# The last row tile in three parts: a half and two quarters

## The edit

VectorE, ScalarE and the store handle the last tile in three parts of the columns: 0 to 1024, 1024 to 1536, 1536 to 2048. The stores of the three parts are issued by SyncE and no longer by GpSimd, and counted on a semaphore of their own. The second half of the last tile's `ffn` runs all 16 steps of one group of 512 columns, then all 16 of the other, and signals after each.

```diff
+        L = C - 1
+        PARTS = [(0, 1024), (1024, 1536), (1536, 2048)]
 # sync
-            for i in range(NU):
-                sync.wait_ge(o_st[(C - NU + i) % NU], ring(C - NU + i, NU))
+            for k, (lo, hi) in enumerate(PARTS):
+                sync.wait_ge(d_out, L + k + 1)
+                sync.dma_start(out=out_h[L * 128:C * 128, lo:hi],
+                               in_=ub[L % NU][:, lo:hi]).then_inc(o_last, 16)
+            for i in range(NU - 1):
+                sync.wait_ge(o_st[(L - NU + 1 + i) % NU], ring(L - NU + 1 + i, NU))
+            sync.wait_ge(o_last, 48)
 # scalar
-            silu(C - 1)
+            for k, (lo, hi) in enumerate(PARTS):
+                scalar.wait_ge(d_y, 2 * L + k + 1)
+                scalar.activation(out=y16[:, L % 2, lo:hi], in_=y16[:, L % 2, lo:hi],
+                                  func=ACT.Silu).then_inc(a_silu, 1)
 # vector
-            yhalf(C - 1, 1)
-            gate(C - 1)
+            for k, (lo, hi) in enumerate(PARTS):
+                if k >= 1:
+                    vector.wait_ge(p_ffn, 2 * L + k + 1)
+                    vector.scalar_tensor_tensor(out=y16[:, L % 2, lo:hi], in0=ffnps[:, lo:hi],
+                                                scalar=st(L, XS), in1=brep[:, lo:hi],
+                                                op0=ALU.mult, op1=ALU.add).then_inc(d_y, 1)
+                vector.wait_ge(a_silu, L + k + 1)
+                vector.wait_ge(d_s, C)
+                vector.tensor_mul(out=zs[:, L % 2, lo:hi], in0=zs[:, L % 2, lo:hi],
+                                  in1=y16[:, L % 2, lo:hi]).then_inc(d_sg, 1)
+                vector.wait_ge(d_sg, L + k + 1)
+                vector.tensor_add(out=ub[L % NU][:, lo:hi], in0=zs[:, L % 2, lo:hi],
+                                  in1=ub[L % NU][:, lo:hi]).then_inc(d_out, 1)
 # tensor
-                ffn(c, 1)
+                    ffn(c, 1)
+            tensor.wait_ge(d_y, 2 * (L - 1) + 2)
+            for og in (2, 3):
+                for t in range(NT):
+                    mm = tensor.matmul(ffnps[:, og * 512:(og + 1) * 512], xT[:, L % NX, t, :],
+                                       wT[:, t, og * 512:(og + 1) * 512],
+                                       start=(t == 0), stop=(t == NT - 1))
+                    if t == NT - 1:
+                        mm.then_inc(p_ffn, 1)
 # gpsimd
-            store(C - 1)
```

More of the change, by code:

```diff
@@ L104, in build @@
         o_st = [sem(f"o_st{i}") for i in range(NU)]
+        o_last = sem("o_last")
         d_cst = sem("d_cst")
```

## The computation

```python
xn = layernorm(x)                                   # x: (8, 4096, 2048) f32
s = butterfly(xn @ W_b_rank @ W_b_state) @ W_c_rank @ W_c_model + D_vec * xn
x_q = round(xn / x_scale)                           # int8 range, a scale for each row
w_q = round(weight / w_scale)                       # int8 range, a scale for each output
y = (x_q @ w_q.T) * x_scale * w_scale + bias        # 2048 x 2048 weight
out = x + s * silu(y)
```

## Baseline

| | |
|---|---|
| time, median of 3 runs | 623.61 us (623.17 to 624.56) |
| time of the profiled execution | 623.77 us |
| span of its slowest core (core 7) | 622.2 us |
| spans of the eight cores | 619.2 to 622.2 us |
| busy: TensorE / VectorE / ScalarE / GpSimd | 539.9 / 489.3 / 376.7 / 63.1 us |

### Its profile

The page is one execution under the profiler, slowest core; times in us unless marked ns, Lnnn a source line. Parts: engine busy times, 40 slices in busy tenths (PEclk is TensorE's granted clock), DMA queues, the critical chain, the costliest instruction groups (busy, mean ns, idle before and its releaser), DMA issues.

```text
span 622.2 us, 8623 instructions; the slowest of 8 cores (619.2 to 622.2 us)
## 1 busy us (share of the span) xinstructions
PE 539.9 (87%) x3008; PEld 263.6 (42%) x3008; DVE 489.3 (79%) x534; ACT 376.7 (61%) x334; POOL 63.1 (10%) x89
## 2 busy tenths in 40 slices
PE   0327384599999999999999999999999999999990
PEld 0126353444444444444444444444444444444440
DVE  0677887678888888888888888888888888888653
ACT  0277667766666666666666666666666666666321
POOL 3011110001111111111111111111111111101000
PEclk9985567699999999999999999999999999999996
DMA  8838596146556565556556565555555555533411
GB/s 233 249 135 166 190 282 241 68 89 172 174 173 172 170 170 170 169 170 170 170 169 171 170 183 173 175 176 173 177 174 173 177 172 176 170 101 103 102 67 69
DMA packets 80764, 102.41 MB, mean 165 GB/s; under 512 B 70290, under 2 KB 70354, under 8 KB 70482
## 3 DMA queue, kind: packets, MB, share of 16 engines
q1 hardware_dynamic: 71168, 50.34, 32.7%
q0 software_dynamic: 7136, 50.87, 22.6%
q10 hardware_dynamic: 2418, 0.66, 0.5%
HBM read 52.05 MB, written 33.55 MB: 138 GB/s over the span
## 4 chain that ended last, share of the span: by engine, by line
PE 83%; DVE 8%; DMA 3%; issue 3%; ACT 2%; DVEq 0%; ACTq 0%; POOLq 0%
PE ffnps L506 72%; PE zps L495 4%; DVE wstat L318 4%; PE zps L484 3%; DMA wcrS<-Wcr 3%; PE tps L472 2%; DVE stats L340 1%; DVE wq L329 1%; DVE wT L335 1%; PE ffnps L527 1%; DVE ub L397 0%; ACT zs L235 0%; ACT wq L195 0%; ACT wT L200 0%; DVE wbsB L309 0%
## 5 line engine op out<-in xcount | busy, mean ns | idle before, releaser
L506 PE MATMUL ffnps<-wT,xT 128*128 128x512 f16 x2048 | 456.4, 381 | 0.0
L506 PEld LDWEIGHTS ffnps<-wT,xT 128*128 128x128 f16 x2048 | 199.1, 98 | 239.6 <-issue 5.1
L235 ACT ACTIVATE zs<-zps,stats 128x1024 f16<-128x1024 f32 x64 | 67.8, 1111 | 165.8 <-PE zps L495 165.8
L376 DVE SCALAR_TENSOR_TENSOR y<-ffnps,stats,brep 128x1024 f16<-128x1024 f32 x64 | 82.0, 1281 | 21.3 <-PE ffnps L506 21.2
L340 DVE TENSOR_REDUCE stats<-q 128x1 f32<-128x2048 f32 x32 | 72.9, 2277 | 8.9 <-ACT q L213 8.9
L397 DVE TENSOR_TENSOR ub<-zs,ub 128x2048 f32<-128x2048 f16 x32 | 73.4, 2293 | 3.7 <-DVE zs L394 0.5
L241 ACT ACTIVATE y<-y 128x2048 f16<-128x2048 f16 x32 | 61.1, 1908 | 11.7 <-DVE y L376 11.7
L213 ACT ACTIVATE q<-ub,stats 128x2048 f32<-128x2048 f32 x32 | 64.2, 2005 | 3.0
L220 ACT ACTIVATE xn<-v,stats 128x2048 f16<-128x2048 f16 x32 | 63.6, 1987 | 0.0
L210 ACT ACTIVATE q<-ub 128x2048 f32<-128x2048 f32 x32 | 61.1, 1909 | 0.1
L472 PE MATMUL tps<-ident,wq 128*128 128x128 f16 x256 | 28.1, 298 | 36.9 <-DVE wq L329 36.7
(11 more groups left out here) (64 smaller groups left out, 204.2 us busy)
## 6 DMA issues: line engine op xcount, KB each, us to landing
ub<-u SPq DMA_DIRECT2D x32, 1024.0 KB, 7.1
out<-ub POOLq DMA_DIRECT2D x32, 1024.0 KB, 4.2
stg<-Wff POOLq DMA_DIRECT2D x16, 1024.0 KB, 10.5
wbrS<-Wbr ACTq DMA_DIRECT2D x1, 512.0 KB, 26.8
wcm<-Wcm POOLq DMA_DIRECT2D x2, 256.0 KB, 17.9
xT<-v SPq DMA_TRANSPOSE x32, 4.5
wbsA<-Wbs ACTq DMA_DIRECT2D x1, 64.0 KB, 11.8
wcrS<-Wcr ACTq DMA_DIRECT2D x1, 64.0 KB, 18.1
```

Source lines behind the costliest of these rows:

```text
L235: scalar.activation(out=zs[:, c % 2, h * 1024:(h + 1) * 1024], in_=zps[:, h * 1024:(h + 1) * 1024], func=ACT.Identity, scale=st(c, XS)).th ...
L376: vector.scalar_tensor_tensor(out=y16[:, c % 2, h * 1024:(h + 1) * 1024], in0=ffnps[:, h * 1024:(h + 1) * 1024], scalar=st(c, XS), in1=bre ...
L506: mm = tensor.matmul(ffnps[:, og * 512:(og + 1) * 512], xT[:, c % NX, t, :], wT[:, t, og * 512:(og + 1) * 512], start=(t == 0), stop=(t == ...
```

## Forecast, written ahead of the run

The prediction took the kernel's end, one chain after the last matmul, as the bound. Arithmetic (4.1 us) and store (1.2 to 3.2) summed to 5.3 to 7.3 us: 623.6 - 6.2 = 617.4 us, between 615.8 and 619.4.

## On the chip

The kernel now needs 1.2% less time.

The change made the kernel faster: the ratio to the time of before is 0.9875 (95% interval 0.9861 to 0.9888), which is 7.8 us of 623.48 (0.0125 x 623.48; 623.48 us is the median of six runs of before). The median after is 615.59 us (five runs, 615.14 to 617.40). A sixth run, in which one die showed a lower granted clock (0.88 to 0.92 on its cores, 0.94 to 0.98 on the others), took 654.81 us, and runs of that kind are left out of every time and ratio in this document. The profiled execution took 615.55 us with a span of 613.9 us, against 623.77 and 622.2 before.

A forecast was written before the change was run, and what follows sets the result against it.

The forecast's parts named there:

- a chain with nothing beside it: After TensorE's last matmul at 607.93 us: second half's scaling 1.29, Silu 1.92, product 1.24, sum 2.30 us, then the store, 6.56.
- The arithmetic: Last tile's scaling to sum, in parts: the last sum would end near 611.0 us instead of 615.1, 4.1 us gained.
- the new order of the matmuls: Last tile's second half, one column group after the other: same matmuls and as many weight loads, so nothing taken off.
- The named way to a slower end: Last 32 matmuls, following each other into one accumulator bank, could take twice 0.22 us: 7 us back, near 625; slower: 0.03.
- The store: Last store, 256 instead of 1024 KB, on SyncE's queue: 3.3 to 5.3 us to span's end against 6.56, 1.2 to 3.2 gained.

## Review

### Why the prediction was right about the chain and wrong about the last store

The forecast was a gain of 6.2 us, to 617.4 us (615.8 to 619.4). The measured gain is 7.8 us; the median, 615.59 us, lies 0.2 us under the range. The main cause of the outcome is that the end behind the last matmul shrank from 14.3 to 6.5 us on the median core, and those 7.8 us are the gain of the whole kernel. They split into 3.5 us of arithmetic (7.18 to 3.65 us from the last matmul to the last sum), 2.8 us for taking the last store from GpSimd's queue (moving that store alone, in the kernel before, took the stretch behind the last sum from 7.1 to 4.3 us), and 1.5 us for the smaller last transfer (with the parts' arithmetic, a whole store of 1024 KB left 4.3 us there, the parts 2.8). Taken in the other order the split is nearly the same: with the parts still stored by GpSimd the stretch was 5.8 us, so 1.3 us go to the size and 3.0 to the queue.

- **That the kernel is bound here by a chain with nothing beside it: right.** What was taken from that chain came back in the time.
- **The arithmetic, forecast at 4.1 us: 3.5 us, a little less.** The last quarter's four pieces (scaling, Silu, product, sum) took 0.74 + 0.63 + 0.42 + 0.69 = 2.48 us and not 2.2: a piece with a quarter of the columns takes more than a quarter of the time (product 1.24 us for 2048 columns, 0.69 for 1024, 0.42 for 512; an estimate from these three is 0.15 us for each piece and 0.27 for each 512 columns). And VectorE, in its fixed order, was busy with the first quarter 0.8 us past the last matmul, and not 0.4, for the same reason: that quarter held it 2.8 us (605.51 to 608.29), where the forecast had 2.5.
- **That the new order of the matmuls costs nothing: right.** The last 32 took 7.07 us in it, and as much when the two column groups alternated again. The named way to a slower end, a stall at one bank, did not come about. The order is even needed: with the groups alternating, the last sum ended 5.54 us behind the last matmul in place of 3.65.
- **The store, forecast at 1.2 to 3.2 us: 4.3 us, the step that failed.** It took the 6.56 us from the store's issue to the end of the span for the time of the transfer, and bounded a quarter's transfer by loads that take 7.1 us in mid-kernel traffic. But the store had landed 4.2 us after its issue; another 2.1 us went to GpSimd's DRAIN, the instruction that each engine executes in the program's closing step, which ran 6.35 us from the issue on and ended at 622.0 us. With SyncE issuing the store, GpSimd's drain ends early (609.0 us) and the end follows the landing. With the part stores put back on GpSimd, and nothing else, the kernel took 618.56 us, 3.0 us more. On the slowest cores the last quarter was then issued 0.5 us later behind the sum (0.56 us against 0.07), landed 0.6 us later (3.0 us against 2.4 from issue), and the drain ended 2.2 us after that.

That the gain came out only 1.6 us over the forecast is in part luck: 2.1 us too little at the store (4.3 against 2.2, the middle of its bounds) met 0.6 us too much at the arithmetic.

The 4.2 us from issue to landing stood on the page of before, as the median of its 32 stores, next to a store issued at 615.66 and a span of 622.2. The 2.3 us that the sum 615.66 + 4.2 = 619.86 leaves to the end were the sign of something after the landing, and the forecast passed over it. The last row of the chain of waits before, which it read as the store (615.64), bears the line of the closing step (L48) and not that of the store (L581): it is the start of the drain.

On the transfers themselves the Trainium skill ("DMA: Bandwidth & Descriptors", section "Anatomy of one DMA — SWDGE (gpsimd) path") gives a fit of 2.0 us plus the bytes at 436 GB/s for a transfer from GpSimd's queue. By it, as an estimate, 1024 KB take 4.4 us and 256 KB 2.6; for the last store the traces show 4.1 to 4.4 and 2.7 to 3.0 from issue to landing, so it agrees within 0.4 us. The same page of the Trainium skill ("Issuing engine by pattern") calls SyncE's queue generally faster; 3.9 us against 4.2 for the same 1024 KB store agrees, but that difference is a ninth of what the queue was worth here (0.3 of 2.8 us).

### What to carry to other kernels

At the end of a kernel, set the landing of the last store beside the end of the span. If GpSimd issued that store and a gap is left, look at the engines' closing drains: here moving the store to SyncE alone gave 2.8 us without touching any arithmetic. Then cut the last tile so that most of its chain runs under the last matmuls, order those matmuls so that the parts become ready one by one, and cost the small pieces by their own fixed share and by the engine that they share, not by proportion.

### What the runs showed of the hardware

GpSimd's drain, its DRAIN instruction in the closing step of the program, tracked the landing of the last store that GpSimd had issued, whatever its own length. On the slowest core of each kernel it took 6.35 us (before), 7.40 (changed), 5.26 (part stores by GpSimd) and 7.27 (the kernel before with its whole last store by SyncE), and ended each time 2.1 to 2.3 us after that landing: 622.0 against 619.86, 609.0 against 606.8, 616.26 against 614.0, and 608.3 against 606.1 us. The same holds on all eight cores of all six kernels, where the landing lay between 2.7 and 6.5 us after the issue. The size of the store made little difference to that rest: 2.2 to 2.3 us for 256 KB, 2.1 to 2.2 for 1024 KB. What the drain does in those 2 us was not tried and stays open.

A quarter's store from SyncE landed after 2.4 to 2.5 us on six cores of the changed kernel and after 2.9 and 3.1 us on cores 0 and 1: from the last sum to the end the six took 2.75 to 2.86 us and the two 3.33 and 3.47. What held those two up stays open.
